# Tiles dealt in turn, the last chunk in pieces of 16 features, and last node groups of 3 and 2 tiles, in a two-layer graph network kernel

## The chip, the cores and the metric

The kernel runs on one core of one Trainium2 chip. The metric is the device time of one execution in microseconds (us), the median over several runs. Five engines work side by side: TensorE (PE, its weight loads are PEld), VectorE (DVE), ScalarE (ACT), GpSimd (POOL) and SyncE (SP), which here only issues DMAs. They meet only at semaphores, so each engine works off its own list of instructions in order.

## The reference

There are N = 3125 nodes with 48 features and 103125 edges, sorted by their destination. Cut to what matters:

```python
h = maximum(layernorm(x), 0)
m = relu(h[src] + edge_attr)                       # layer 0
x = x + (1 + eps) * h + segment_sum(m, dst)
h = maximum(layernorm(x), 0)
phi = h @ phi_w.T + phi_b                          # layer 1
e = (h[dst] - h[src]) @ theta_w.T + theta_b + phi[src]
x = x + segment_max(e, dst)                        # empty segments give 0
```

Layer 0 is a gather by src, an addition, and a segmented sum; layer 1 is a gather from a table that is a product of h and the weights, and a segmented maximum.

## The kernel before, in words

**Edges.** Each of the 128 partitions holds a run of 806 successive edges, cut into 26 chunks of T = 31. In each chunk the rows of the table of nodes for the first Q = 16 edges of each partition are fetched by TensorE, and those of the other G = 15 by GpSimd with one indirect DMA each from a copy of the table in DRAM (L427, 390 in a layer).

**TensorE's fetch.** The table of 25 tiles of 128 nodes stands in `parts` twice, as a rounded part and a rest, for precision. The tiles form H = 5 groups of Z = 5. A one-hot matrix for each group is compared out of keys (DVE makes groups 0 to 2 at L758, ACT groups 3 and 4 at L501 and L506), and 160 matmuls of 240 columns in a chunk (L1050), in NS = 4 passes j, give for each edge the five candidates of its row within a group. DVE then picks one of the five with predicated copies by three bit masks (L802, `pick`). Before, group h is made of tiles 5h to 5h+4; keys and masks are computed from src with shifts and a multiplication.

**The scan.** ACT writes messages with time innermost (`fill_msg`, L547), DVE scans them in NF = 3 pieces of 16 features (L765), ACT unpacks them (L537) and SP stores them to `scan_d` (L326). This is pipelined over chunks. The last chunk is cut at CUT = 25 edges: the first 25 go through message, scan, unpacking and store, then the last TB = 6.

**Between the layers.** When the scan is stored, GpSimd fetches the row at each node's last edge, one indirect DMA per tile (L468, 25). DVE works in groups NODES of 5, 5, 5, 5, 4 and 1 tiles: segment sum to x, layer norm (L993 to L723), with the square root on ACT (`root`, L482). PE transposes (L1099), ACT copies (`copy_transposed`, L662), PE multiplies by the weights (L1108), ACT copies the table (`copy_tables`, L668 and L669) and casts it to `parts` (L488), DVE takes the rest (L727) and ACT casts that too. SP stores the table (L307), and GpSimd begins layer 1 only when all of it has landed. The order on ACT and PE is written out by hand. The same fetch of last rows follows layer 1, then the result goes out.

**The prologue.** SP loads inputs, DVE makes the keys, which go to DRAM and come back broadcast (L298), and the layer norm of x gives the first table in two groups FIRST of 15 and 10 tiles. Layer 0's first indirect DMA waits for both stores of the table.

While layer 0 runs, ACT also makes `rowsel` (`select_rows`, L602 to L606, in blocks of 11, 11 and 3 tiles) and PE and ACT count rows with it (`find_row`, L1034, and `count_row`).

The last lines of GpSimd's list show what both ends of a layer wait for:

```python
pool.wait_ge(edges_in, 64)
for L in range(2):
    pool.wait_ge(table_out[L], 16 * len((FIRST, NODES)[L]))
    for k in range(CHUNKS):
        gather_chunk(L, k)
```

Of the kernel before, what the change touches and what calls it, by code (L numbers as in the profile page):

```python
# [5 lines left out]
P = 128  # L6
# [13 lines left out]
def gnn_two_layer_kernel(nc, x, src, src_cols, dst, edge_attr, eps, theta_t, theta_b, phi_t, phi_b, out):  # L20
# [28 lines left out]
    assert A == Z * H and Z * D <= SLOT and 13 * (A - 1) >> 6 == H - 1  # L49
# [12 lines left out]
    NODES = [(h * Z, (h + 1) * Z) for h in range(H - 1)] + [(A - Z, A - 1), (A - 1, A)]  # L62
# [3 lines left out]
    HALF = COLS // 2  # L66
    assert A < CHUNKS
# [4 lines left out]
    with ExitStack() as ctx:  # L72
# [20 lines left out]
        parts = sb("parts", [P, H, SPLITS, Z * D], F32R)  # L93
# [61 lines left out]
        edges_in = sem("edges_in")  # L155
# [20 lines left out]
        consts_ready = sem("consts_ready")  # L176
        squares_ready = sem("squares_ready")
# [28 lines left out]
        unpacked = [sem(f"unpacked{L}") for L in range(2)]  # L206
        cum_mm = sem("cum_mm")
# [36 lines left out]

        def of_tiles(n, a, b):

            if a % Z == 0 and b % Z == 0:
                return parts[:, a // Z:b // Z, n, :]
            return parts[:, a // Z, n, a % Z * D:(a % Z + b - a) * D]

        def side_by_side(tile, a, b):
            if a % Z == 0 and b % Z == 0:
                return tile[:, a:b, :].rearrange("p (h z) f -> p h (z f)", z=Z)
            return tile[:, a:b, :].rearrange("p a f -> p (a f)")
# [9 lines left out]
        low_i, high_i = as_int(msg), as_int(state[1])  # L264
# [11 lines left out]
        block_i, group_i = (as_int(v)[:, 0:CHUNKS * Q].rearrange("p (k q) -> p k q", q=Q) for v in (msg, state[1]))  # L276

        @block.sync
        def _(sp):
# [7 lines left out]
            def load_edges(tile, v):  # L287
                head = v[0:(P - 1) * COLS].rearrange("(p t) -> p t", p=P - 1)
                sp.dma_start(tile[:, 0:LAST], full_cols(v)).then_inc(edges_in, 16)
                sp.dma_start(tile[0:P - 1, LAST:COLS], head[:, LAST:COLS]).then_inc(edges_in, 16)  # L290

            load_edges(src_i, src)
# [22 lines left out]
            store_table(0, hid, *FIRST[1], 2)  # L315
            for s in range(2):
                load_attr(s, s)
# [6 lines left out]
            def store_chunk(L, k, s, t0=0, t1=T, more=0):  # L324
                sp.wait_ge(unpacked[L], k + 1 + more)
# [148 lines left out]
        def _(act):  # L474
# [89 lines left out]
            def chunk(L, k, s, r, nexts, first=False):  # L564
# [19 lines left out]
                if L == 0 and first:  # L584
                    select_rows()
# [563 lines left out]
```

## Time and profile before

| | |
|---|---|
| Median of 3 runs | 1111.01 us (1110.2 to 1111.8) |
| The profiled execution's own time | 1108.91 us |
| Its span, first to last instruction | 1106.9 us |
| Mean granted TensorE clock | 0.946 of full speed |
| PE busy | 1000.3 us (90%), 8580 matmuls |
| DVE busy | 960.1 us (87%) |
| ACT busy | 807.3 us (73%) |
| POOL busy | 798.9 us (72%), 861 instructions |
| DMA | 111.41 MB, mean 101 GB/s |

Busy time is the sum of an engine's instructions, without the time in which it issues DMAs or waits. PE is the busiest engine by this, but a busy share doesn't tell which engine sets the time in a stage; for that the chain of waits and the order of time are read. In a row of the order of time the first two numbers are the start and the length in us; a bracket at its end tells for how long the engine had been idle and what ended that.

### The profile page before, as it was taken

Reading aid. Unit: us, or ns where it says so; the run is one execution under the profiler, and the core shown is the slowest. Engines: PE = TensorE matmul, PEld = TensorE weight load, DVE = VectorE, ACT = ScalarE, POOL = GpSimd, SP = SyncE. Lnnn points to the kernel's source line nnn. Section 1 sums busy time; section 2 is a strip of 40 time slices with the busy share of each in tenths; the row PEclk is TensorE's granted clock in tenths of the full one; section 3 lists DMA queues with packets and bytes.
Section 4 is the critical chain, followed back from the end, with each engine's and each line's share of the span. In section 5 each row is a group of like instructions: output and inputs, shape, how many; then the busy total and the mean of one; then the engine's idle time right before and its main releaser. Section 6 shows DMA issues by size and latency. Waiting matters only on the chain.

```text
span 1106.9 us, 22701 instructions
## 1 busy us (share of the span) xinstructions
PE 1000.3 (90%) x8580; PEld 990.8 (90%) x8580; DVE 960.1 (87%) x1401; ACT 807.3 (73%) x630; POOL 798.9 (72%) x861
## 2 busy tenths in 40 slices
PE   1999999999999999994689999999999999999940
PEld 1999999999999999994689999999999999999940
DVE  8899999999999999987758989988998989889742
ACT  4889898988888988885255777767787778768620
POOL 5777777777777777774747777777777777777745
PEclk9999999999999999997569999998999999999955
DMA  7153534353444353542122333333333333323222
GB/s 193 40 168 99 164 103 159 103 159 110 152 110 152 101 160 95 162 117 65 24 48 68 86 94 85 94 85 94 85 94 85 94 85 94 85 79 81 74 46 32
DMA packets 73291, 111.41 MB, mean 101 GB/s; under 512 B 29138, under 2 KB 62770, under 8 KB 73264
## 3 DMA queue, kind: packets, MB, share of 16 engines
q1 hardware_dynamic: 46512, 90.64, 23.5%
q0 software_dynamic: 26752, 20.45, 13.1%
q8 instruction: 12, 0.20, 0.1%
q14 instruction: 15, 0.12, 0.0%
HBM read 69.37 MB, written 41.65 MB: 100 GB/s over the span
## 4 chain that ended last, share of the span: by engine, by line
POOL 37%; PE 35%; issue 16%; ACT 6%; DVE 4%; DMA 1%; POOLq 0%; ACTq 0%; DVEq 0%
PE banks L1050 34%; POOL attr L427 33%; POOL val L468 4%; ACT gap L501 2%; ACT onehot L506 2%; DVE state L765 1%; ACT msg L547 1%; PE banks L1034 1%; DMA val<-scan_d,end_i 0%; DVE onehot L758 0%; DVE banks L802 0%; ACT rows L604 0%; ACT rows L602 0%; ACT banks L554 0%; ACT signed L495 0%
## 5 line engine op out<-in xcount | busy, mean ns | idle before, releaser
L1050 PE MATMUL banks<-parts,onehot 128*128 128x240 f32 x8320 | 958.6, 278 | 36.3 <-DVE onehot L758 22.5
L1050 PEld LDWEIGHTS banks<-parts,onehot 128*128 128x128 f32 x8320 | 952.1, 191 | 39.7 <-issue 19.3
L427 POOL DMA_INDIRECT attr<-table_d,src_i x390 | 368.1, 944 | 130.6 <-issue 118.5
L427 POOL DMA_INDIRECT gat<-table_d,src_i x390 | 368.7, 945 | 129.1 <-issue 118.5
L758 DVE TENSOR_SCALAR onehot<-keyraw,level 128x2052 fp32r<-128x2052 f16 x156 | 365.6, 2344 | 9.0 <-DVE attr L815 6.6
L537 ACT COPY rows<-state 128x1488 f32<-128x1488 f32 (+1 forms) x52 | 152.7, 2937 | 126.2 <-DVE state L765 117.0
L802 DVE COPY_PREDICATED banks<-mine,banks 128x384 f32<-128x384 uint8 (+1 forms) x416 | 189.7, 456 | 28.6 <-PE banks L1050 15.0
L547 ACT ACTIVATE msg<-attr 128x1488 f32<-128x1488 f32 (+1 forms) x52 | 154.1, 2963 | 79.1 <-DMA attr<-table_d,src_i 59.5
L501 ACT ACTIVATE gap<-keyraw,below 128x2052 f16<-128x2052 f16 x104 | 208.6, 2006 | 1.7
L506 ACT ACTIVATE onehot<-gap 128x2052 fp32r<-128x2052 f16 x104 | 199.4, 1918 | 1.7
L765 DVE TENSOR_TENSOR_SCAN state<-banks,msg 128x512 f32<-128x512 f32 (+1 forms) x156 | 178.3, 1198 | 1.8
L802 DVE COPY_PREDICATED attr<-mine,banks 128x192 f32<-128x192 uint8 x208 | 78.7, 378 | 7.2
L468 POOL DMA_INDIRECT val<-scan_d,end_i x50 | 48.9, 979 | 38.2 <-issue 25.9
L815 DVE TENSOR_TENSOR attr<-banks,attr 128x192 f32<-128x192 f32 x104 | 37.1, 357 | 3.6
L817 DVE COPY attr<-banks 128x192 f32<-128x192 f32 x104 | 37.1, 357 | 3.6
L771 DVE COPY msg<-state 128x48 f32<-128x48 f32 x50 | 12.3, 247 | 31.0 <-ACT msg L547 31.0
L541 ACT ACTIVATE banks<-same 128x496 f32 (+2 forms) x52 | 30.4, 585 | 0.1
L495 ACT ACTIVATE signed<-banks,node 128x403 bf16<-128x403 f32 x50 | 30.0, 600 | 0.0
L827 DVE TENSOR_TENSOR attr<-banks,gat 128x720 f32<-128x720 f32 (+2 forms) x27 | 23.6, 873 | 4.2 <-DMA gat<-table_d,src_i 3.7
L482 ACT ACTIVATE nstat<-nstat,ln_eps 128x5 f32<-128x5 f32 (+4 forms) x8 | 2.4, 300 | 33.0 <-DVE nstat L717 33.0
L1080 PE MATMUL banks<-carry,fixsel 128*128 128x49 f32 x100 | 21.8, 414 | 0.6 <-DVE carry L963 0.6
L1080 PEld LDWEIGHTS banks<-carry,fixsel 128*128 128x128 f32 x100 | 21.5, 332 | 0.9 <-DVE carry L963 0.9
(144 smaller groups left out, 234.4 us busy)
## 6 DMA issues: line engine op xcount, KB each, us to landing
scan_d<-rows SPq DMA_DIRECT2D x50, 744.0 KB, 3.4
keyraw<-key_d SPq DMA_DIRECT2D x52, 513.0 KB
attr<-in_edge_attr_dram SPq DMA_DIRECT2D x24, 744.0 KB, 4.5
gat<-table_d,src_i POOLq DMA_INDIRECT x390
attr<-table_d,src_i POOLq DMA_INDIRECT x390, 2.5
scan_d<-rows SPq DMA_DIRECT2D x2, 600.0 KB
val<-scan_d,end_i POOLq DMA_INDIRECT x50, 2.5
attr<-in_edge_attr_dram SPq DMA_DIRECT2D x1, 651.0 KB, 4.8
```

Of the source, the lines that this page charges most:

```text
L427: nc.gpsimd.indirect_dma_start(out=to[:, t, :], out_offset=None, in_=table_d[L].ap(), in_offset=bass.IndirectOffsetOnAxis(ap=src_i[:, of:o ...
L468: nc.gpsimd.indirect_dma_start(out=val[:, a, :], out_offset=None, in_=scan_d[L].ap(), in_offset=bass.IndirectOffsetOnAxis(ap=end_i[:, a:a ...
L501: nc.scalar.activation(gap[:].rearrange("p (r c) -> p r c", r=KROWS), keys_of(s), ACT.Abs, bias=below[:, h:h + 1]).then_inc(gap_made, 1)
L506: nc.scalar.activation(onehot[s][:, h, :], gap[:], ACT.Relu, bias=1.0, scale=-1.0).then_inc(onehot_act[L], 1)
L537: nc.scalar.copy(rows[s][:, t0:t1, :], tile[:, :, 1:t1 - t0 + 1].rearrange("p f t -> p t f")).then_inc(unpacked[L], 1)
L547: nc.scalar.activation(to[:, :, 1:t1 - t0 + 1].rearrange("p f t -> p t f"), attr[s][:, t0:t1, :], ACT.Relu if L == 0 else ACT.Copy).then_i ...
L758: nc.vector.tensor_scalar(onehot[s][:, h, :], keys_of(s), level[:, h:h + 1], None, ALU.is_equal).then_inc(onehot_dve[L], 1)
L765: nc.vector.tensor_tensor_scan(to[:, n * w:(n + 1) * w], keep_part, msg_part[:, n * w:(n + 1) * w], 0.0, *scan_ops(L)).then_inc(scanned[L], 1)
L802: return nc.vector.copy_predicated(to, mine[s][:, bit, q0:q0 + n].unsqueeze(2).to_broadcast([P, n, width * D]), ps[:, 0:n, a * D:b * D])
L815: nc.vector.tensor_tensor(own, ps[:, 0:n, 0:D], own, ALU.add).then_inc(psum_read[0], 1)
L1050: last_one = nc.tensor.matmul(ps_gat[j % 2][:, o, 0:Z * D], onehot[s][:, h, q * P:(q + 1) * P], parts[:, h, n, :], start=(h == 0 and o % 2 ...
L1080: last_one = nc.tensor.matmul(ps_fix[:, a // FB, o:o + D + 1], fixsel[:, a * P:(a + 1) * P], carry[:], start=True, stop=True)
```

## The change

Six things are changed; `parts`, the order of tiles and the node groups are shared by several.

1. Tiles are dealt in turn: group h now holds tiles h, h+5, h+10, h+15 and h+20. `parts` is laid out as rest/part, tile, feature, and a matmul's moving operand is `parts[:, n, h:A:H, :]`, five runs of 48. Keys and masks come from src by comparisons and a rounded division. PE's first matmul of a layer waits for all casts of the table.
2. In the prologue the layer norm is interleaved over its two groups, its square is moved to ACT, and SP loads dst and the second chunk's keys behind the stores of the table.
3. `rowsel` is made in two steps: one block ahead of the first chunk's message, the others behind it; PE's first four looped chunks are written out so that they wait for one block only.
4. The last chunk's message, scan and unpacking go in pieces of 16 features; DVE unpacks the third piece and the last 6 edges. `find_ends` comes behind the last scan.
5. NODES is 5, 5, 5, 5, 3 and 2 tiles.
6. On ACT the order of square roots, copies and casts between the layers is new, and the casts of the rests come last.

```diff
-    NODES = [(h * Z, (h + 1) * Z) for h in range(H - 1)] + [(A - Z, A - 1), (A - 1, A)]
+    NODES = [(h * Z, (h + 1) * Z) for h in range(H - 1)] + [(A - Z, A - 2), (A - 2, A)]
...
-        parts = sb("parts", [P, H, SPLITS, Z * D], F32R)
+        parts = sb("parts", [P, SPLITS, A, D], F32R)
...
-            load_edges(dst_i, dst)
             sp.wait_ge(key_out, 16)
-            for s in range(2):
-                load_key(0, s, s)
+            load_key(0, 0, 0)
...
             store_table(0, hid, *FIRST[0], 1)
             store_table(0, hid, *FIRST[1], 2)
+            load_edges(dst_i, dst, dst_in)
+            load_key(0, 1, 1)
...
-                for n, (t0, t1) in enumerate(((0, CUT), (CUT, T))):
-                    store_chunk(L, CHUNKS - 1, 1, t0, t1, n)
+                sp.wait_ge(unpacked[L], CHUNKS - 1 + NF - 1)
+                sp.wait_ge(unpacked_dve[L], 1)
+                store_chunk(L, CHUNKS - 1, 1, 0, CUT)
+                sp.wait_ge(unpacked_dve[L], 2)
+                store_chunk(L, CHUNKS - 1, 1, CUT, T)
...
-            pool.wait_ge(edges_in, 64)
+            pool.wait_ge(src_in, 48)
...
+            def square(n, a, b):
+                act.wait_ge(centred, n)
+                nc.scalar.activation(hid[:, a:b, :], cen[:, a:b, :], ACT.Square).then_inc(squared, 1)
...
                 if L == 0 and first:
-                    select_rows()
+                    select_rows(0, 1)
                 picks_done(L, k, s, r)
                 fill_msg(L, msg, s)
...
+                if L == 0 and first:
+                    select_rows(1, BLOCKS)
...
-                fill_msg(L, by_time(msg[:].rearrange("p f t -> p (f t)")[:, 0:D * (CUT + 1)], CUT + 1), s, 0, CUT)
-                if L == 0:
-                    count_row(k - 1, 1)
-                unpack(L, NF * (k + 1), s, r, by_time(state[1][:].rearrange("p f t -> p (f t)")[:, 0:D * (CUT + 1)], CUT + 1), 0, CUT)
+                act.wait_ge(scanned[L], NF * k)
+                msg_a, state_a = (by_time(v[:].rearrange("p f t -> p (f t)")[:, 0:D * (CUT + 1)], CUT + 1) for v in (msg, state[1]))
+                kind = ACT.Relu if L == 0 else ACT.Copy
+                def fill_part(to, f0, f1, t0, t1):
+                    nc.scalar.activation(to[:, f0:f1, 1:t1 - t0 + 1].rearrange("p f t -> p t f"), attr[s][:, t0:t1, f0:f1], kind
+                                         ).then_inc(last_msg[L], 1)
+                for n in range(NF):
+                    fill_part(msg_a, n * FT, (n + 1) * FT, 0, CUT)
...
-                fill_msg(L, by_time(msg_b, TB + 1), s, CUT, T)
-                unpack(L, NF * (k + 1) + 1, s, r, state_b, CUT, T)
+                fill_part(by_time(msg_b, TB + 1), 0, D, CUT, T)
+                act.wait_ge(stored[L][s], 16 * (r + 1))
+                for n in range(NF - 1):
+                    act.wait_ge(scanned[L], NF * k + n + 1)
+                    f0, f1 = n * FT, (n + 1) * FT
+                    nc.scalar.copy(rows[s][:, 0:CUT, f0:f1], state_a[:, f0:f1, 1:CUT + 1].rearrange("p f t -> p t f")
+                                   ).then_inc(unpacked[L], 1)
...
             root_of(0)
             copy_transposed(0)
-            root_of(1)
-            copy_tables(0)
-            root_of(2)
-            copy_transposed(1)
-            root_of(3)
-            for g in range(1, len(NODES)):
-                if g + 1 < len(NODES):
-                    copy_transposed(g + 1)
-                copy_tables(g)
-                cast_part(1, g - 1, 1, cen, *NODES[g - 1])
-                root_of(g + 3)
-            cast_part(1, len(NODES) - 1, 1, cen, *NODES[-1])
+            for g in range(3):
+                root_of(g + 1)
+                copy_table(g)
+                copy_own(g)
+                copy_transposed(g + 1)
+            cast_rest(0)
+            root_of(4)
+            copy_table(3)
+            copy_transposed(4)
+            root_of(5)
+            copy_own(3)
+            copy_transposed(5)
+            copy_table(4)
+            copy_own(4)
+            copy_table(5)
+            copy_own(5)
+            for g in range(1, 6):
+                cast_rest(g)
...
-                for j in range(2, NS):
-                    pick(L, k, s, j, r)
+                pick(L, k, s, 2, r)
                 if L == 0:
                     add_gathered(k, s, r, 0, G - TB).then_inc(added, 1)
+                pick(L, k, s, 3, r)
+                if L == 0:
                     dve.wait_ge(added, k + 1)
                     all_summed(k)
-                scan_features(L, state_a, keep_a, msg_a, CUT)
-                if L == 0:
-                    add_gathered(k, s, r, G - TB, G).then_inc(summed, 1)
-                    find_ends()
+                    add_gathered(k, s, r, G - TB, G).then_inc(summed, 1)
...
+                for n in range(NF):
+                    dve.wait_ge(last_msg[L], n + 1)
+                    nc.vector.tensor_tensor_scan(flat_a[:, n * w:(n + 1) * w], keep_a, msg_a[:, n * w:(n + 1) * w], 0.0,
+                                                 *scan_ops(L)).then_inc(scanned[L], 1)
+                carry_over(L, k + 1, NF * CHUNKS, msg_b, state_a[:, :, CUT], TB)
+                dve.wait_ge(stored[L][s], 16 * (r + 1))
+                f0 = (NF - 1) * FT
+                nc.vector.tensor_copy(rows[s][:, 0:CUT, f0:D], state_a[:, f0:D, 1:CUT + 1].rearrange("p f t -> p t f")
+                                      ).then_inc(unpacked_dve[L], 1)
...
-                        if j == 0 and first:
-                            pe.wait_ge(part_cast[L][SPLITS - 1], parts_until(L, h))
+                        if j == 0 and first and h == 0:
+                            pe.wait_ge(part_cast[L][SPLITS - 1], len((FIRST, NODES)[L]))
...
-                                    ps_gat[j % 2][:, o, 0:Z * D], onehot[s][:, h, q * P:(q + 1) * P], parts[:, h, n, :],
+                                    ps_gat[j % 2][:, o, 0:Z * D], onehot[s][:, h, q * P:(q + 1) * P], parts[:, n, h:A:H, :],
```

PE's own order between the layers is not touched: from g = 1 on it transposes group g+1 and then multiplies group g.

The list of SP's DMAs in the prologue, before, from the store of the keys to the two stores of the table (`state` holds dst for the time being):

```order
L294 DMA key_d<-rows 128x806
L289 DMA state<-in_dst_dram 128x763
L290 DMA state<-in_dst_dram 127x43
L298 DMA keyraw<-key_d 128x3x684 x2
L307 DMA table_d<-hid 128x15x48
L307 DMA table_d<-hid 128x10x48
```

And the same stretch now:

```order
L300 DMA key_d<-rows 128x806
L304 DMA keyraw<-key_d 128x3x684
L311 DMA table_d<-hid 128x15x48
L311 DMA table_d<-hid 128x10x48
L294 DMA state<-in_dst_dram 128x763
L296 DMA state<-in_dst_dram 112x43
L296 DMA state<-in_dst_dram 15x43
L304 DMA keyraw<-key_d 128x3x684
```

Dst and the second load of keys stood ahead of the table's stores, and now stand behind them.

ACT's list in layer 0's last chunk, before (`msg` and `state` are the first 25 edges, `val` and `state_b` the last 6):

```order
L493 COPY rowno<-banks 128x1
L495 ACTIVATE signed,signs<-banks,node 128x403
L547 ACTIVATE msg<-attr 128x25x48
L495 ACTIVATE signed,signs<-banks,node 128x403
L537 COPY rows<-state 128x1200
L547 ACTIVATE val<-attr 128x6x48
L537 COPY rows<-state_b 128x288
```

And now:

```order
L508 COPY rowno<-banks 128x1
L510 ACTIVATE signed,signs<-banks,node 128x403 x2
L651 ACTIVATE msg<-attr 128x25x16 x3
L651 ACTIVATE val<-attr 128x6x48
L665 COPY rows<-state 128x25x16 x2
```

The message of the last six edges moved ahead of the unpacking, and two of the four pieces of unpacking left ACT for DVE.

ACT's list between the layers, before, from the transposed copy of group 2 (`nstat` rows are the square roots of groups 4 and 5, `attr` rows the transposed copies, `cen`, `hid` and `parts` of 240 columns the tables and casts of a group of five):

```order
L662 COPY attr<-banks 48x640
L668 COPY cen<-banks 128x240
L669 COPY hid<-banks 128x240
L488 CAST parts<-cen 128x240
L488 CAST parts<-val 128x240
L482 ACTIVATE nstat<-nstat,ln_eps 128x4
L662 COPY attr<-banks 48x640
L668 COPY cen<-banks 128x240
L669 COPY hid<-banks 128x240
L488 CAST parts<-cen 128x240
L488 CAST parts<-val 128x240
L482 ACTIVATE nstat<-nstat,ln_eps 128x1
```

And now, from the same copy of group 2 (the first `nstat` row is group 3's, then come group 4 with 3 tiles and group 5 with 2):

```order
L694 COPY attr<-banks 48x640
L493 ACTIVATE nstat<-nstat,ln_eps 128x5
L703 COPY cen<-banks 128x240
L707 COPY hid<-banks 128x240
L503 CAST parts<-cen 128x240
L694 COPY attr<-banks 48x640
L503 CAST parts<-val 128x240
L493 ACTIVATE nstat<-nstat,ln_eps 128x3
L703 COPY cen<-banks 128x240
L694 COPY attr<-banks 48x384
L493 ACTIVATE nstat<-nstat,ln_eps 128x2
```

Group 4's root stood ahead of the table copy of group 2 and now stands behind it; group 5's stood ahead of the table copy of group 3 and stands behind it too.

## Rows read from the trace of the kernel before

**Rows 1.** The page's chain that ended last, by engine.

```profile
POOL 37%; PE 35%; issue 16%; ACT 6%; DVE 4%; DMA 1%; POOLq 0%; ACTq 0%; DVEq 0%
```

**Rows 2.** The page's groups of instructions: busy, mean ns, idle before and releaser.

```profile
L427 POOL DMA_INDIRECT attr<-table_d,src_i x390 | 368.1, 944 | 130.6 <-issue 118.5
L427 POOL DMA_INDIRECT gat<-table_d,src_i x390 | 368.7, 945 | 129.1 <-issue 118.5
```

**Rows 3.** Order of time (start, us, engine, line), layer 0's end and first fetch.

```profile
508.25 0.94 POOL L427 DMA_INDIRECT gat<-table_d,src_i  x1 [0.30 <-issue]
511.75 2.46 ACT L547 ACTIVATE msg<-attr 128x1200 f32<-128x1200 f32 x1 [4.89 <-DVEq L832]
514.49 2.85 DVE L765 TENSOR_TENSOR_SCAN state<-banks,msg 128x416 f32<-128x416 f32 x3
517.37 2.45 ACT L537 COPY rows<-state 128x1200 f32<-128x1200 f32 x1 [2.73 <-DVE state L765]
521.61 0.71 ACT L537 COPY rows<-state_b 128x288 f32<-128x288 f32 x1 [1.17 <-DVE state_b L927]
524.86 1.07 POOL L468 DMA_INDIRECT val<-scan_d,end_i  x1 [12.21 <-DMA scan_d<-rows]
```

**Rows 4.** Busy time in a stretch of chunk 2: span, PE, PEld, DVE, ACT, POOL.

```profile
66.30:84.60 18.30, 18.30 (x166) 18.24 (x165) 17.70 (x25) 15.99 (x15) 14.03 (x15) 1.00 0.46 134
```

**Rows 5.** Order of time in the prologue.

```profile
3.94 0.74 DVE L743 TENSOR_SCALAR state<-rows 128x806 int32<-128x806 int32 x1
6.47 1.00 DVE L747 TENSOR_TENSOR rows<-state,msg 128x806 f16<-128x806 int32 x1
7.39 0.90 DVE L713 TENSOR_REDUCE nstat<-xin 128x15 f32<-128x720 f32 x1
12.70 4.94 SPq L307 DMA_DIRECT2D table_d<-hid  x2
16.29 0.66 DVE L723 SCALAR_TENSOR_TENSOR hid<-cen,nstat 128x480 f32<-128x480 f32 x1
22.01 1.06 POOL L427 DMA_INDIRECT gat<-table_d,src_i  x1 [10.58 <-DMA table_d<-hid]
```

**Rows 6.** The stores of the table in the first 30 us, issue to landing.

```profile
DMA to landing us min/median/max: 4.2/5.7/7.2
```

**Rows 7.** Order of time, chunks 0 and 1 of layer 0.

```profile
26.55 23.69 PE L1050 MATMUL banks<-parts,onehot 128*128 128x240 f32 x198 [0.20 <-DVE onehot L758]
51.66 2.96 ACT L547 ACTIVATE msg<-attr 128x1488 f32<-128x1488 f32 x1
60.17 6.22 PE L1050 MATMUL banks<-parts,onehot 128*128 128x240 f32 x40 [2.30 <-DVE attr L815]
```

**Rows 8.** Order of time, layer 1's last chunk and first fetch.

```profile
1059.94 2.44 ACT L537 COPY rows<-state 128x1200 f32<-128x1200 f32 x1 [3.16 <-DVE state L765]
1062.28 0.71 ACT L547 ACTIVATE val<-attr 128x288 f32<-128x288 f32 x1
1067.40 0.94 POOL L468 DMA_INDIRECT val<-scan_d,end_i  x1 [11.31 <-issue]
```

**Rows 9.** Order of time, two copies with a stride and one without.

```profile
34.40 0.74 ACT L554 COPY banks<-attr 128x720 f32<-128x720 f32 x1
72.87 0.21 DVE L771 COPY msg<-state 128x48 f32<-128x48 f32 x1
546.07 0.36 ACT L668 COPY cen<-banks 128x240 f32<-128x240 f32 x1 [1.72 <-PE banks L1108]
```

**Rows 10.** Order of time, between the layers, group 3 to the end.

```profile
552.40 0.41 DVE L993 TENSOR_TENSOR val<-val,has 128x240 f32<-128x240 f32 x1 [2.54 <-DMA val<-scan_d,end_i]
557.12 2.29 PE L1108 MATMUL banks<-wcat,attr 65*128 65x96 f32 x10
560.17 0.30 ACT L482 ACTIVATE nstat<-nstat,ln_eps 128x4 f32<-128x4 f32 x1 [3.16 <-DVE nstat L717]
567.53 0.21 ACT L668 COPY cen<-banks 128x48 f32<-128x48 f32 x1
569.48 0.94 POOL L427 DMA_INDIRECT attr<-table_d,src_i  x1 [12.04 <-DMA table_d<-cen]
```

**Rows 11.** Order of time, the last group's result.

```profile
1100.83 0.21 DVE L1024 TENSOR_TENSOR val<-val,hid 128x48 f32<-128x48 f32 x1
```

More of the change, by code:

```diff
@@ L48, in gnn_two_layer_kernel @@
     QW = KROWS * KROW
-    assert A == Z * H and Z * D <= SLOT and 13 * (A - 1) >> 6 == H - 1
+    assert A == Z * H and Z * D <= SLOT
     DH = 3
@@ L206, in gnn_two_layer_kernel @@
         unpacked = [sem(f"unpacked{L}") for L in range(2)]
+        last_msg = [sem(f"last_msg{L}") for L in range(2)]
+        unpacked_dve = [sem(f"unpacked_dve{L}") for L in range(2)]
         cum_mm = sem("cum_mm")
@@ L929, in last_chunk @@
                 dve.wait_ge(scanned[L], NF * CHUNKS + 1)
+                nc.vector.tensor_copy(rows[s][:, CUT:T, :], state_b[:, :, 1:TB + 1].rearrange("p f t -> p t f")
+                                      ).then_inc(unpacked_dve[L], 1)
+                if L == 0:
+                    find_ends()
             def find_ends():
@@ L995, in _ @@
                 layernorm_relu(g + 3, a, b).then_inc(hid_ready, 1)
-                if g > 1:
+                if g in (2, 3):
                     take_rest(1, g - 2, cen, *NODES[g - 2])
-            for g in range(len(NODES) - 2, len(NODES)):
+            for g in range(2, len(NODES)):
                 take_rest(1, g, cen, *NODES[g])
@@ L1027, in _, with find_row @@
         def _(pe):
-            def find_row(k, half):
-                pe.wait_ge(rowsel_ready, 1)
+            def find_row(k, half, blocks):
+                pe.wait_ge(rowsel_ready, blocks)
                 pe.wait_ge(row_read, 2 * k + half + 1)
@@ L1034, in find_row, with gather_chunk @@
                 nc.tensor.matmul(ps_row[:, 0:HALF], sel, dst_c[:, cols], start=True, stop=True).then_inc(row_mm, 1)
-            def gather_chunk(L, k, s, first=False):
+            def gather_chunk(L, k, s, first=False, blocks=BLOCKS, looks=(1, NS - 1)):
                 for j in range(NS):
@@ L1054, in gather_chunk @@
                     last_one.then_inc(groups_done[L], 1)
-                    if L == 0 and not first and j in (1, NS - 1):
-                        find_row(k - 1, int(j > 1))
-            def parts_until(L, h):
-                return sum(a < (h + 1) * Z for a, _ in (FIRST, NODES)[L])
+                    if L == 0 and not first and j in looks:
+                        find_row(k - 1, int(j == looks[1]), blocks)
             def layer(L):
                 gather_chunk(L, 0, 0, True)
-                with pe.Fori(0, PAIRS - 1) as i:
+                for k in range(1, 5):
+                    gather_chunk(L, k, k % 2, blocks=1)
+                with pe.Fori(2, PAIRS - 1) as i:
                     for d in range(2):
                         gather_chunk(L, 2 * i + 1 + d, 1 - d)
-                gather_chunk(L, CHUNKS - 1, 1)
+                gather_chunk(L, CHUNKS - 1, 1, looks=(0, 2))
             def stitch(L):
```

164 lines of the change are left out of this document (94 added, 70 removed).

## The prediction, made before the changed kernel ran

> **What bounds the kernel now.** I read the chain of waits first, then the groups of instructions, then the order of time at both ends of each layer. PE is busiest, but the chain spends more on POOL than on PE, and 16% on issue [rows 1], which is the gap between POOL's indirect DMAs. Each of the 390 in a layer takes 0.945 us, and nearly all idle time before them is issue, 118.5 us or 0.30 each [rows 2]. So POOL hardly ever waits once it has begun: 15 of them are 15 x 1.249 = 18.73 us a chunk. PE's free pace is 18.3 us a chunk [rows 4], 0.4 below. From 22.01 us [rows 5] 389 steps of 1.25 lead to 508.25 [rows 3], and from 569.48 [rows 10] to 1055.2. Time is thus four things: when POOL begins layer 0, twice 487 us of indirect DMAs, what lies between the last one of layer 0 and the first of layer 1 (508.25 to 569.48), and what follows 1055.2. An edit counts only if it moves one of these.
>
> **Part 1, POOL's start.** Keys: before, five DVE operations from 3.94 to 7.47 [rows 5]. Now three; at 0.74, 0.6 and 1.0 they end near 6.35, so 1.1 are saved. Layer norm: before, 7.39 to 12.68 for 15 tiles and to 16.95 for 10 (the last operation 16.29 + 0.66), with a take_rest of 0.9 in it. At 0.90 for 720 columns and 0.66 for 480, DVE now does centring (to 8.2, then 9.55), two sums of squares (to 11.1), and two scalings (to 12.3 and 13.2). ACT's two squares, about 0.8 and 0.6 as contiguous copies [rows 9], lie beside DVE's centring and first sum. The second store of the table is issued at 13.2, not 16.95: 3.75 earlier. Those stores took 4.2 and 7.2 us to land [rows 6]; the one of 7.2 was queued behind two broadcasts of keys and dst, of which dst and one broadcast are now behind it. I take 4.2 as before and 0.25 for the shorter queue: POOL starts 4.0 earlier, at 18.0. Bounds: 4.6 with a quick landing, and 1.5 if the first store's 7.2 us stays (12.3 + 7.2 = 19.5, and the second right behind).
>
> Does PE follow? Its first matmul now waits for all casts, near 18.7, and the two rests that DVE takes after its first one-hot (0.9 + 0.66) cost the other one-hots nothing net. The first pass needs ACT's last one-hot, near 24.6; before, the row at 26.55 begins with group 2 of that pass [rows 7], so it ended near 29.3. Now it ends near 25.5, 3.8 earlier. Chunk 0's message waited behind three blocks of rowsel until 51.66 and held up PE until 60.17, and the 40 matmuls behind that hole took 6.22 instead of 4.6 [rows 7]. Now one block is ahead; two are behind (6.3 us on ACT), and what is late next is ACT's one-hot of group 4 for chunk 2, due near 65.0 where PE would come at 62. Before, PE reached that point at 69.95; with 1.6 for a slow stretch after the hole PE gains about 3.4. Is that enough? PE's free run would have ended layer 0 at 66.23 + 24 x 18.32 = 506 or so, in the trace it ended at 509 since POOL paced it. 506.6 - 3.4 = 503.2 against 509.1 - 4.0 = 505.1: POOL still paces it, with 1.9 us to spare. Writing out four of PE's chunks and comparing masks differently lies under these waits and counts nothing. **Term: -4.0 (1.5 to 4.6).**
>
> **Part 2, layer 0's last chunk.** Before: message 511.75 to 514.2, three scans to 517.34, unpacking to 519.8, then the message, scan and unpacking of six edges to 522.3, and POOL at 524.86 [rows 3]. A message piece has 400 elements. From 2.46 for 1200 and 0.71 for 288 ACT's strided work costs 0.17 + 1.9 ns an element, so 0.93. The first piece starts 0.5 earlier, since one addition of 0.6 moved ahead of the last pick. On the clock of before: pieces end 512.15, 513.05, 514.0, the small message 514.7; the scans at 0.95 each end 513.15, 514.1, 515.05; ACT's two unpackings end 515.65 and 516.6. DVE carries over (515.35), copies piece three, scans six edges (0.86) and copies 288. DVE's strided copy has one near row, 48 elements in 0.21, as quick as contiguous ones of that size [rows 9]; 0.16 + 1.05 ns an element gives 0.58 and 0.46. At ACT's rate both copies would be 0.9 and 0.7. So the second store goes out at 517.4 (to 518.0), not at 522.35. The first, of 600 KB, goes out at 516.65, not 519.85, and its landing then becomes the limit: POOL at 521.0, **3.9 earlier (3.2 to 4.6)**. find_ends now behind the scan ends at 518.7, under the landing.
>
> The Trainium skill, SBUF — State Buffer, section "Door 1: The DMA port swizzle", says that SBUF is read in lines of 16 bytes and that each access to a new line pays. By that rule DVE's copies would pay as ACT's do, 0.6 us more in each layer, and POOL still waits for the first store; the DVE row of 0.21 speaks against it, at 48 elements only.
>
> **Part 3, between the layers.** POOL's 25 fetches move 3.9 earlier, so group 3's rows land at 548.5, not 552.40 [rows 10]. But ACT's new order costs some of that. Group 3's scaled rows: DVE took 3.6 from its start to 556.0; now 552.65, since ACT's root of group 3 stands behind the table of group 1 (0.5). PE transposes group 3 (1.05 until the multiply can start), then multiplies group 2, 2.29 [rows 10], to 556.1. Only then can ACT copy table 2 and its own rows and cast (0.8 together), copy transposed group 3 (0.6), cast rest 0 (0.3) and take the root of group 4: at 557.8, to 558.1. DVE has had the squares of that group since 555.15, so it waits 2.7 us where it waited 0.4 before; the root stood at 560.17 there [rows 10]. Group 4 is ready at 558.7. DVE's five passes over group 5 (1.75) end at 560.45, but its root stands behind table 3, so behind transpose 4 (0.75) and multiply 3 (2.3) to 561.8: root 562.5, group 5 ready 563.35. Transpose and copy 1.0, multiplies 4 and 5 (6 and 4 matmuls of 0.23) to 566.2, table 5 at 566.3, not 567.53 [rows 10]. The store's issue and landing stay (567.7 to 569.48), so layer 1 starts at 568.25 on the old clock, **1.2 earlier (0 to 2.5)** instead of 3.9. Without the group sizes it would be less: the group of 2 saves transposing and copying behind the group of 4.
>
> PE begins layer 1 when all rests are cast, 568.35, not 566.66; PE then has 11 us of slack on POOL's pace (1041 free against 1052), so nothing of it shows.
>
> **Part 4, layer 1's last chunk.** The same pieces: before, unpacking at 1059.94, the small message only at 1062.28 and POOL at 1067.40 [rows 8]. The first message starts at 1054.3 as before (no addition here). Scans end at 1058.2, ACT's two unpackings at 1060.3, DVE's last copy at 1060.5. The first store goes out 2.1 earlier than 1062.4, the second 4.0 earlier than 1064.9. By the 5.0 us from first store to POOL's start the gain is 2.1, by the 2.5 from the second 4.0; the queue was not full, so I take **3.2 (2.1 to 4.0)**.
>
> **Part 5, the end.** The last rows land as before relative to POOL's start. Two tiles instead of one cost 3 x 0.05 more after it, but DVE is no longer busy with group 4 (it was until 1100.0); last result 1100.9 for 1101.04 [rows 11]. SP issues three DMAs, not two, 0.35. **Term: +0.2.**
>
> **Sum.** 4.0 + 1.2 + 3.2 - 0.2 = 8.2. The profiled execution took 1108.9 (span 1106.9 and 2.0 around it), so 1100.7; the median of the runs is 2.1 above that, so 1111.0 - 8.2 = **1102.8 us**.
>
> **Rivals.**
> A, the strided moving operand makes each matmul slower. No matmul of before reads five runs of 48 with gaps. ACT reading runs of 48 with gaps of 48 needs 0.36 for 240 [rows 9], no more than contiguous, which speaks against it; ACT's single-element strides, at 1.9 ns instead of 1.0, for it. The point where it decides is low: PE has 1.9 us to spare over 4160 matmuls in layer 0, 0.46 ns each, and about 8 us in layer 1, 1.9 ns. At 5 ns each the layers are 18.9 and 13 us longer: 1102.8 + 32 = 1135, slower. It needs 2.4 ns to eat the gain.
> The page above has a reading of this too: runs of 48 cross lines no more often than a contiguous read, so by it the stride is free.
> B, the prologue's stores land late: the DMA queue, not the layer norm, sets POOL's start. For it the 7.2 us of the first store; against it 894 KB taken from ahead of it. Gain 1.0 to 1.5 there: 1105.5.
> C, ACT's new order doesn't hold up DVE, and the gather's 3.9 and the 2.4 of the smaller last group both come through: 5 more, 1097.8. For it: group 4 was never late before. Against: the order of instructions.
> D, the pieces gain only their first store's 2.1 to 3.2, since stores land late and copies by DVE are slow, and part 3 passes none of it on: 1105.3.
>
> **How the numbers follow.** Forecast 0.53, A 0.10, B 0.15, C 0.10, D 0.12. A measurement tells from no change what is over 0.2%, 2.2 us. All but A are beyond that; of A 0.07 is slower, the rest is split. With a little from B and D at their worst: faster 0.87, same 0.05, slower 0.08. The forecast's own range is 1099.5 to 1106.5, from the bounds of the terms; with part of B, C and D 1098 to 1107.5, leaving out A and half of C.
>
> **What would show it.** POOL's first indirect DMA at 18.0 and unbroken steps of 1.25; the first fetch of last rows 12.7 us behind layer 0's last indirect DMA (16.6 before) and 9.1 behind layer 1's (12.2 before); DVE's reciprocals of groups 4 and 5 waiting 2 to 3 us for ACT; layer 1's first indirect DMA 60.0 behind layer 0's last (61.2 before). It is wrong if a chunk in mid-layer takes more than 18.8 us, if POOL waits for anything but issue, or if those reciprocals don't wait.

## The result and the profile after

The changed kernel takes 1103.28 us (median of 4 runs, 1102.46 to 1104.79) beside 1110.61 for the kernel before; the ratio is 0.9938, with a 95% interval of 0.9922 to 0.9954. Timed again with five runs it was 1103.87 (1101.84 to 1105.09) beside 1109.16, ratio 0.9946 (0.9933 to 0.9960). So 5 to 7 us went. The forecast was 1102.8 and 8.2 us less.

That near hit hides a miss. Time is read at six places of POOL's list, where the prediction put it. Row by row, before is [rows 5], [rows 3] twice, [rows 10], the row shown first here, and [rows 8]:

```profile
1055.15 0.94 POOL L427 DMA_INDIRECT attr<-table_d,src_i  x1 [0.30 <-issue]
```

After, in the order of time (start and length in us, engine, line; in the bracket how long the engine had been idle, and what ended that):

```profile
17.88 1.06 POOL L438 DMA_INDIRECT gat<-table_d,src_i  x1 [6.71 <-DMA table_d<-hid]
504.63 0.94 POOL L438 DMA_INDIRECT gat<-table_d,src_i  x1 [0.30 <-issue]
520.86 2.42 POOL L479 DMA_INDIRECT val<-scan_d,end_i  x1 [11.82 <-DMA scan_d<-rows]
568.25 0.94 POOL L438 DMA_INDIRECT attr<-table_d,src_i  x1 [13.92 <-DMA table_d<-cen]
1054.40 0.95 POOL L438 DMA_INDIRECT attr<-table_d,src_i  x1 [0.30 <-issue]
1063.20 0.94 POOL L479 DMA_INDIRECT val<-scan_d,end_i  x1 [7.86 <-issue]
```

| Stretch | before | after | change | forecast |
|---|---|---|---|---|
| to layer 0's first indirect DMA | 22.01 | 17.88 | -4.13 | -4.0 |
| layer 0's 390, first to last (389 steps) | 486.24 | 486.75 | +0.51 | 0 |
| last one to first fetch of last rows | 16.61 | 16.23 | **-0.38** | **-3.9** |
| first fetch to layer 1's first indirect DMA | 44.62 | 47.39 | +2.77 | +2.7 |
| layer 1's 390, first to last | 485.67 | 486.15 | +0.48 | 0 |
| last one to first fetch | 12.25 | 8.80 | -3.45 | -3.2 |
| first fetch to the span's end | 39.5 | 39.8 | +0.3 | +0.2 |

The changes sum to -3.9, the difference of the two spans (1106.9 and 1103.0). Six of the seven rows are within about 0.5 us of the forecast; the third misses it by 3.5. Of the signs that the prediction named, the first indirect DMA (17.88 for 18.0), the unbroken steps, layer 1's first fetch (8.8 for 9.1) and the waiting reciprocals came; layer 0's first fetch (16.23 for 12.7) and the way from layer 0's last indirect DMA to layer 1's first (63.6 for 60.0) didn't. The profiled execution of the changed kernel was the slowest of its four, 1104.79, and that of before a quick one, which is why the spans differ by less than the medians.

Where did layer 0's last chunk lose its 3.5 us? PE's rows there, and ACT's that it waited for:

```profile
486.76 0.34 PE L1108 MATMUL banks<-dst_c,rowsel 128*128 128x403 f16 x1
486.80 5.12 PE L1124 MATMUL banks<-parts,onehot 128*128 128x240 f32 x40
494.43 0.16 PE L1107 MATMUL banks<-pidx_h,rowsel 128*128 128x1 f16 x1 [2.51 <-ACT signed L510]
494.48 10.85 PE L1124 MATMUL banks<-parts,onehot 128*128 128x240 f32 x80
491.06 2.78 ACT L565 ACTIVATE msg<-attr 128x1488 f32<-128x1488 f32 x1 [0.35 <-DVEq L896]
493.65 0.55 ACT L510 ACTIVATE signed<-banks,node 128x403 bf16<-128x403 f32 x1
```

The first pass of the last chunk is followed by a row search (L1107). It writes to the same bank (the buffer of a matmul's result) as the search before it, and may only write once ACT has counted that one. In ACT's list the count stands behind chunk 24's message: that began at 491.06, 0.35 us behind ACT's one-hots, and the count is done at 494.3, so PE stood for 2.5 us. Before, the same search stood a pass later, and the count, done at 498.1, was waiting for it:

```profile
497.47 0.56 ACT L495 ACTIVATE signed<-banks,node 128x403 bf16<-128x403 f32 x1
499.87 0.18 PE L1033 MATMUL banks<-pidx_h,rowsel 128*128 128x1 f16 x1
499.93 9.29 PE L1050 MATMUL banks<-parts,onehot 128*128 128x240 f32 x80
509.37 1.35 DVE L802 COPY_PREDICATED banks<-mine,banks 128x384 f32<-128x384 uint8 x3 [1.71 <-PE banks L1050]
```

And the 80 matmuls behind the hole took 10.85 us instead of 9.3. Busy time by stretch tells why (the span, then PE, PEld, DVE, ACT and POOL with their instructions, then the granted clock as a share of full speed; the last two numbers are DMA's):

```profile
490.80:494.40 3.60, 1.12 (x8) 0.93 (x9) 2.27 (x7) 3.34 (x4) 2.83 (x3) 1.00 0.53 166
494.40:496.00 1.60, 1.57 (x8) 1.60 (x9) 1.60 (x2) 0.01 (x1) 1.07 (x2) 0.50 0.13 21
496.00:505.00 9.00, 9.00 (x75) 9.00 (x74) 4.99 (x9) 5.30 (x9) 6.87 (x8) 0.90 0.36 106
```

PE was busy 1.12 us of 3.6, and then the clock was granted at 0.50, that is 1.2 GHz, with 8 matmuls in 1.6 us. Hole and clock together are 2.5 and 1.55 us, and PE ended the chunk 5.4 us behind the start of POOL's last indirect DMA instead of 1.0. DVE's last pick and all behind it follow:

```profile
510.16 1.35 DVE L866 COPY_PREDICATED banks<-mine,banks 128x384 f32<-128x384 uint8 x3 [2.34 <-PE banks L1124]
511.98 2.46 ACT L651 ACTIVATE msg<-attr 128x400 f32<-128x400 f32 x3 [5.73 <-DVEq L896]
516.16 0.56 DVE L994 COPY rows<-state 128x400 f32<-128x400 f32 x1
517.53 0.42 DVE L1000 COPY rows<-state_b 128x288 f32<-128x288 f32 x1
```

From the pick at 510.16 to the first fetch are 10.7 us; before it was 15.5 (509.37 to 524.86). So this path does what was forecast and more, but it begins later.

Between the layers the two reciprocals of DVE that the prediction named wait for ACT's roots, and the last table copy, of 2 tiles, is the counterpart of the one at 567.53 in [rows 10]:

```profile
558.35 0.18 DVE L767 RECIPROCAL nstat<-nstat 128x3 f32<-128x3 f32 x1 [2.85 <-ACT nstat L493]
562.82 0.17 DVE L767 RECIPROCAL nstat<-nstat 128x2 f32<-128x2 f32 x1 [2.34 <-ACT nstat L493]
566.08 0.24 ACT L703 COPY cen<-banks 128x96 f32<-128x96 f32 x1 [0.18 <-PE banks L1180]
```

### The profile page after: what moved, and what is told of

The parts are those of the page before. It is cut to its first block, busy times and chain, and to the rows that moved or that the text cites. A ratio compares the mean times of both kernels' runs of the same rounds, so it can differ in the third digit from the quotient of the medians.

```text
span 1103.0 us, 22625 instructions
## 1 busy us (share of the span) xinstructions
PE 1002.4 (91%) x8580; PEld 993.1 (90%) x8580; DVE 957.8 (87%) x1396; ACT 806.6 (73%) x636; POOL 800.8 (73%) x861
## 4 chain that ended last, share of the span: by engine, by line
POOL 66%; issue 23%; PE 5%; DVE 3%; DMA 2%; ACT 1%; POOLq 0%; DVEq 0%; ACTq 0%
POOL gat L438 32%; POOL attr L438 30%; PE banks L1124 4%; POOL val L479 4%; PE banks L1180 1%; DMA val<-scan_d,end_i 0%; DMA attr<-table_d,src_i 0%; DMA table_d<-hid 0%; DVE banks L866 0%; ACT msg L565 0%; DVE state L988 0%; DVE below L800 0%; PE banks L1171 0%; DMA gat<-table_d,src_i 0%; DVE state L830 0%
## 5 line engine op out<-in xcount | busy, mean ns | idle before, releaser
L555 ACT COPY rows<-state 128x1488 f32<-128x1488 f32 x50 | 148.4, 2967 | 124.0 <-DVE state L830 114.9
L565 ACT ACTIVATE msg<-attr 128x1488 f32<-128x1488 f32 x50 | 149.1, 2982 | 68.1 <-DMA attr<-table_d,src_i 41.4
L830 DVE TENSOR_TENSOR_SCAN state<-banks,msg 128x512 f32<-128x512 f32 x150 | 172.6, 1206 | 1.7
L836 DVE COPY msg<-state 128x48 f32<-128x48 f32 x50 | 12.6, 251 | 20.3 <-ACT msg L565 20.3
L1096 DVE TENSOR_TENSOR val<-val,cen 128x240 f32<-128x240 f32 (+2 forms) x6 | 2.3, 376 | 20.6 <-DMA val<-scan_d,end_i 20.6
```

The costliest lines, as they stand in the source:

```text
L555: nc.scalar.copy(rows[s][:, t0:t1, :], tile[:, :, 1:t1 - t0 + 1].rearrange("p f t -> p t f")).then_inc(unpacked[L], 1)
L565: nc.scalar.activation(to[:, :, 1:t1 - t0 + 1].rearrange("p f t -> p t f"), attr[s][:, t0:t1, :], ACT.Relu if L == 0 else ACT.Copy).then_i ...
L830: nc.vector.tensor_tensor_scan(to[:, n * w:(n + 1) * w], keep_part, msg_part[:, n * w:(n + 1) * w], 0.0, *scan_ops(L)).then_inc(scanned[L], 1)
```

## The experiments

**The yardstick.** The changed kernel itself.

> The changed kernel itself, timed beside the kernel before on this chip as the yardstick of the runs that follow. Expected 1103 us, ratio 0.9935. Its trace should show the same hole of TensorE in layer 0's last chunk: about 2.5 us idle behind the first pass, ended by ScalarE's row count, and the first fetch of last rows about 16.2 us behind layer 0's last indirect DMA.

Measured: 1103.87, and in its trace the hole is there again (2.55 us), first fetch 16.2 behind the last indirect DMA. The 389 steps of each layer took 486.06 and 485.78 us here, so the half microsecond more in the first trace belongs to that execution and not to the kernel. Its five runs spread over 3.3 us.

**The row searches back behind passes 1 and 3.** The changed kernel has its searches in the last chunk behind passes 0 and 2. This line of the change is missing from the diff as it is shown ahead, and the prediction had not priced it:

```diff
-                gather_chunk(L, CHUNKS - 1, 1, looks=(0, 2))
+                gather_chunk(L, CHUNKS - 1, 1)
```

> The changed kernel with TensorE's two row searches of the last chunk back behind its passes 1 and 3 instead of 0 and 2. Theory 1 (the early search makes TensorE wait for ScalarE's row count, 2.7 us, and the slow stretch after the hole costs 1.6 more): TensorE ends layer 0's last chunk 0.8 us behind GpSimd's last indirect DMA instead of 5.3, the first fetch of last rows comes 12.7 us behind it instead of 16.2, and the kernel takes 3.5 to 4 us less than the changed one, 1099.5. Rival (TensorE's free pace is the limit there, since GpSimd began earlier than TensorE could follow): TensorE still ends 4 us or more behind, and the time stays within 1 us of the changed kernel.

Measured: 1099.46 (1099.35 to 1099.78), 4.4 us less than the changed kernel, ratio to before 0.9913 (0.9899 to 0.9926). The hole is gone, and the runs spread over 0.4 us only. Order of time:

```profile
495.58 0.18 PE L1107 MATMUL banks<-pidx_h,rowsel 128*128 128x1 f16 x1
495.64 9.28 PE L1124 MATMUL banks<-parts,onehot 128*128 128x240 f32 x80
504.05 0.95 POOL L438 DMA_INDIRECT gat<-table_d,src_i  x1 [0.30 <-issue]
515.78 2.40 POOL L479 DMA_INDIRECT val<-scan_d,end_i  x1 [7.33 <-DMA scan_d<-rows]
```

80 matmuls take 9.28 us again, and the first fetch comes 11.73 behind the last indirect DMA, as by theory 1. The rival, that PE can't follow POOL, falls, since PE was back in step as soon as the wait was gone.

**The same edit on the kernel before.** It asks whether the hole needs anything else of the change.

```diff
-                gather_chunk(L, CHUNKS - 1, 1)
+                gather_chunk(L, CHUNKS - 1, 1, looks=(0, 2))
```

> The kernel before with one edit: TensorE's row searches of layer 0's last chunk behind passes 0 and 2, as in the changed kernel. Theory 1 (this edit alone makes TensorE wait for ScalarE's row count of the chunk before): a hole of 2.5 us behind the first pass of that chunk, slower matmuls behind it, the first fetch of last rows 20 to 21 us behind the last indirect DMA instead of 16.6, and 1113, 4 us more than before. Rival (the hole needs ScalarE's new last chunk): no hole, 1109.

Measured: 1114.12, ratio 1.0038 (1.0024 to 1.0051), slower by 4.2 us. One row of the search, the matmuls behind it, and the first fetch (508.51 was the last indirect DMA):

```profile
498.23 0.16 PE L1033 MATMUL banks<-pidx_h,rowsel 128*128 128x1 f16 x1 [2.50 <-ACT signed L495]
498.28 10.85 PE L1050 MATMUL banks<-parts,onehot 128*128 128x240 f32 x80
529.44 1.07 POOL L468 DMA_INDIRECT val<-scan_d,end_i  x1 [16.52 <-DMA scan_d<-rows]
```

The hole, the slow 80 and the 20.9 us are what was expected. The edit alone costs about what its undoing gains.

**ACT's roots of groups 4 and 5 earlier.**

```diff
             for g in range(3):
                 root_of(g + 1)
+                if g == 2:
+                    root_of(4)
                 copy_table(g)
                 copy_own(g)
                 copy_transposed(g + 1)
+            root_of(5)
             cast_rest(0)
-            root_of(4)
-            copy_table(3)
             copy_transposed(4)
-            root_of(5)
+            copy_table(3)
             copy_own(3)
```

> The changed kernel with ScalarE's roots of groups 4 and 5 ahead of the table copies of groups 2 and 3, and the transposed copy of group 4 and cast of rest 0 ahead of table 3. Theory 1 (VectorE waits 2.85 and 2.34 us for these roots and the tables follow one for one): both waits fall to 0.4, the last table copy comes 3 us earlier, and the kernel takes 3 us less than the changed one, 1100.3. Rival (TensorE's transposes and multiplies at half clock set the end of this stretch, whatever the roots do): VectorE's waits go, but the last table copy moves less than 1 us and so does the time.

Measured: 1100.85, 3.0 less than the changed kernel, ratio 0.9922 (0.9908 to 0.9935). The reciprocals of groups 4 and 5 wait 0.36 us each, and from the first fetch to layer 1 are 44.1 us instead of 47.3. The rival, PE's pace as the limit (its clock is granted at 0.50 in this stretch, before and after), falls.

**Both edits.**

> Both edits together. If they act on separate stretches of one chain through GpSimd the gains add: 6.5 to 7 us less than the changed kernel, 1096.5, ratio to the kernel before near 0.9875. If fetches arriving 3.5 us earlier find VectorE still busy with the first groups, 1 us of it is lost, 1097.5. If TensorE's pace were the limit at the end of layer 0, only the roots' 3 us would show, 1100.3.

Measured: 1096.58 (1096.27 to 1096.93), ratio 0.9886 (0.9870 to 0.9901). That is 7.3 us less than the changed kernel, the sum of the gains of 4.4 and 3.0 to within 0.1: the stretches lie one after the other on one chain. It is 12.6 us less than before and the best version here. Its rows:

```profile
550.76 0.18 DVE L768 RECIPROCAL nstat<-nstat 128x3 f32<-128x3 f32 x1 [0.36 <-ACT nstat L493]
557.82 0.24 ACT L703 COPY cen<-banks 128x96 f32<-128x96 f32 x1 [0.18 <-PE banks L1181]
560.00 0.94 POOL L438 DMA_INDIRECT attr<-table_d,src_i  x1 [10.71 <-DMA table_d<-cen]
```

The runs below start from the kernel with the row searches back (1099.46), since its times spread least.

**The prologue's queue as before.** Dst and both loads of keys again ahead of the table's stores:

```diff
+            load_edges(dst_i, dst, dst_in)
             sp.wait_ge(key_out, 16)
-            load_key(0, 0, 0)
+            for s in range(2):
+                load_key(0, s, s)
...
             store_table(0, hid, *FIRST[1], 2)
-            load_edges(dst_i, dst, dst_in)
-            load_key(0, 1, 1)
```

> The kernel with the row searches back behind passes 1 and 3 (1099.5), in which SP again loads dst and both chunks' keys ahead of the stores of the table. It tells how much of part 1's 4 us is the layer norm and how much the queue. If the queue (rival B's mechanism) matters as I priced it, 894 KB more ahead of the stores: the first indirect DMA at 20 to 21 instead of 18.0 and the time 2 to 3 us longer, 1102. If only the layer norm matters: at 18.0 to 18.5, and the same time.

Measured: 1101.72 (1101.37 to 1103.94), 2.3 longer. The first indirect DMA, and the landings of the table's two stores:

```profile
20.49 1.06 POOL L438 DMA_INDIRECT gat<-table_d,src_i  x1 [9.31 <-DMA table_d<-hid]
DMA to landing us min/median/max: 6.3/6.6/6.8
```

And the landings in the changed kernel's first 30 us:

```profile
DMA to landing us min/median/max: 3.8/4.0/4.2
```

So of the 4.1 us of part 1 the layer norm with the keys gives 1.5 by itself and the shorter queue the other 2.6, and a store behind that queue takes 2.6 us more to land. Rival B's mechanism is real, and its 1.5 is what comes with the old queue; it didn't show in the changed kernel since the change moved the loads.

**The last chunk whole.** Message and unpacking in one piece each, in ACT's order of before, in both layers. DVE's two unpackings go back to ACT too (not shown), so this prices the pieces and the sharing out together:

```diff
-                for n in range(NF):
-                    fill_part(msg_a, n * FT, (n + 1) * FT, 0, CUT)
+                fill_part(msg_a, 0, D, 0, CUT)
+                act.wait_ge(stored[L][s], 16 * (r + 1))
+                act.wait_ge(scanned[L], NF * (k + 1))
+                nc.scalar.copy(rows[s][:, 0:CUT, :], state_a[:, :, 1:CUT + 1].rearrange("p f t -> p t f")
+                               ).then_inc(unpacked[L], 1)
...
-                    dve.wait_ge(last_msg[L], n + 1)
+                    dve.wait_ge(last_msg[L], 1)
```

> The kernel with the row searches back behind passes 1 and 3 (1099.5), in which the last chunk's message goes whole and ScalarE unpacks whole and in the order of before, in both layers. By part 2 and 4 the pieces are worth 3.9 (3.2 to 4.6) and 3.2 (2.1 to 4.0) up to the first fetch of last rows. In layer 0 the first fetch should come at 15.6 to 16.2 us behind the last indirect DMA instead of 11.7, in layer 1 at 12.2 instead of 8.7, so 1107 if every part passes through the stretch between the layers. Rival D (landings set the pace, the pieces gain little): 1102 or less.

Measured: 1106.53 (ten runs), ratio to before 0.9976 (0.9966 to 0.9985), 7.1 more than with pieces. Its first fetches:

```profile
520.97 2.17 POOL L478 DMA_INDIRECT val<-scan_d,end_i  x1 [11.21 <-DMA scan_d<-rows]
1067.05 0.94 POOL L478 DMA_INDIRECT val<-scan_d,end_i  x1 [11.04 <-issue]
```

They are 15.63 behind layer 0's last indirect DMA (505.34) and 11.99 behind layer 1's (1055.06), where pieces have 11.73 and 8.70. Pieces and DVE's share are worth 3.9 and 3.3 us. Rival D falls.

**A contiguous moving operand.** It fetches other tiles than asked, so its result isn't the reference's.

```diff
-parts[:, n, h:A:H, :]
+parts[:, n, h * Z:(h + 1) * Z, :]
```

> The kernel with the row searches back (1099.5) whose gather matmuls read five neighbouring tiles, one run of 240, instead of five runs of 48; it fetches other tiles than asked, so its result isn't the reference's. Rival A was that the gaps cost: then 80 matmuls take less than the 9.15 us of the strided kernel. If the gaps are free, as I hold: the same 9.15 to within 0.02 and the same time, within 0.5 us.

Measured: 1099.58 beside 1099.46. The same 80 matmuls of chunk 3 in this kernel, and then in the strided one:

```profile
89.73 9.28 PE L1124 MATMUL banks<-parts,onehot 128*128 128x240 f32 x80
```

```profile
89.53 9.28 PE L1124 MATMUL banks<-parts,onehot 128*128 128x240 f32 x80
```

Five runs of 48 cost nothing that shows. Rival A falls.

**All of rowsel ahead of chunk 0's message.**

```diff
                 if L == 0 and first:
-                    select_rows(0, 1)
+                    select_rows(0, BLOCKS)
...
-                if L == 0 and first:
-                    select_rows(1, BLOCKS)
```

> The kernel with the row searches back (1099.5) in which all three blocks of rowsel are again made ahead of chunk 0's message. By part 1 TensorE then loses what it lost before, so its free run ends layer 0 at about 502.6 against 505 for GpSimd's pace: TensorE's free stretch grows or shrinks, layer 0's last indirect DMA stays at 504.1 and so does the time, within 1 us. Rival (TensorE's start sets layer 0's end): 3 us or more longer.

Measured: 1099.97, 0.5 more than 1099.46, with layer 0's last indirect DMA at 504.02 (504.05 with the split). The split is worth nothing that shows: PE's early chunks are off the chain.

**Last groups of 4 and 1.**

```diff
-[(A - Z, A - 2), (A - 2, A)]
+[(A - Z, A - 1), (A - 1, A)]
```

> The kernel with the row searches back behind passes 1 and 3 (1099.5) with last groups of 4 and 1 tiles instead of 3 and 2, all else as changed. In part 3 the group of 3 and 2 was to be the part that saves: a transposed copy and a multiply of 4 tiles stand behind group 4's late root instead of 3. Group 4's root waits for table 2 either way, so layer 1's first indirect DMA should come 0.3 to 1 us later and the time be 1100. If the sizes do nothing while ScalarE's roots pace the groups: within 0.2 of 563.1 and 1099.5.

Measured: 1100.26, 0.8 more. But the kernel before, timed beside each, was 0.7 higher here too (1109.88 for 1109.16), and the ratios are 0.9914 and 0.9913. Layer 1's first indirect DMA is 47.66 behind the first fetch; with groups of 3 and 2 and the same order on ACT that was 47.28 to 47.63 in seven traces. No gain of the group sizes shows; it is 0.4 us at most.

**DVE's fixsel behind the carries.** `fixsel` is the matrix with which PE brings the carries of the scan to the nodes that run over several partitions; DVE makes it by a comparison of 3200 columns. In the best version it runs beside POOL's first fetch of last rows, which takes 2.40 us:

```profile
515.41 1.88 DVE L1052 TENSOR_SCALAR fixsel<-fixsel,flag 128x3200 f32<-128x3200 f32 x1
515.85 2.40 POOL L479 DMA_INDIRECT val<-scan_d,end_i  x1 [7.32 <-DMA scan_d<-rows]
```

In the kernel before it ended at 524.04, ahead of the first fetch at 524.86, which took 1.07 [rows 3]. The prediction didn't price that the change brings the two together:

```profile
522.16 1.88 DVE L977 TENSOR_SCALAR fixsel<-fixsel,flag 128x3200 f32<-128x3200 f32 x1
```

The edit starts from the best version (1096.58).

```diff
-            stitch(0, select_carries)
+            stitch(0)
+            select_carries()
```

> The kernel with both edits (1096.6), with VectorE's comparison of 3200 columns (fixsel, 1.88 us) moved behind the copy of the carries. With it beside GpSimd's first fetch of last rows that fetch took 2.4 us instead of 1.06. If the two disturb each other, the first fetch falls to 1.1 here and another one beside the moved comparison grows. The corrections by TensorE start 1.9 us later, and so do VectorE's first groups; group 3, which waits for its rows, starts at most 1.3 earlier. Time: 1 us less to 1 us more.

Measured: 1097.68, 1.1 more, of which 0.7 is also in the kernel before beside it (ratios 0.9889 and 0.9886); in the trace the stretch from the first fetch to layer 1 is 1.0 longer. POOL's first and third fetch of last rows:

```profile
516.47 1.08 POOL L479 DMA_INDIRECT val<-scan_d,end_i  x1 [7.30 <-DMA scan_d<-rows]
519.12 2.16 POOL L479 DMA_INDIRECT val<-scan_d,end_i  x1 [0.30 <-issue]
```

And the comparison of 3200 columns that ran beside the third:

```profile
518.40 2.07 DVE L1052 TENSOR_SCALAR fixsel<-fixsel,flag 128x3200 f32<-128x3200 f32 x1
```

In both places the indirect DMA beside it takes 1.2 to 1.3 us more, and moving it here doesn't help.

## Why the prediction was right or wrong, point by point

**What bounds the kernel** was right. POOL's 389 steps took 486.75 and 486.15 with nothing but issue between them, and each experiment that moved the time by 2 us or more moved POOL's list by about as much. The 389 steps differ by execution, from 486.05 to 487.28 in layer 0 over all these traces, without any other wait; what makes an execution slower there stays open.

**Part 1** came out right in its sum, 4.13 for 4.0, and wrong in its split, so the sum is partly luck. It put 3.75 on the earlier issue of the second store and 0.25 on the shorter queue. With the queue of before the same layer norm gives 1.5 us: an earlier store then just waits longer, 6.3 to 6.8 us instead of 4.2. The queue's part was mis-sized, 0.25 for 2.6; the lower bound of the term, 1.5, is what the old queue gives. That PE would not pace layer 0 held (its margin of 1.9 us was worked out from 506.6, where the sum shown gives 505.9), and a worse start for PE (rowsel whole) left POOL's last indirect DMA where it was.

**Part 2** is the step that failed: "POOL at 521.0, 3.9 earlier". That is on the clock of before; the row at 520.86 comes from a POOL that began 4.1 earlier, so it is 0.4 and not 3.9 of gain. The path from the last pick on was right, and short by a us: 4.9 from the 16.61 of before to the 11.73 without the hole, of which pieces and DVE's share are 3.9, and the other 1.0 (16.61 to 15.63) comes from what else the change does there. What failed stood one step ahead of it, "in the trace it ended at 509 since POOL paced it": the prediction took PE's end in the last chunk as unchanged and never priced the row searches that the change moves from passes 1 and 3 to 0 and 2. That moved wait took 2.5 us, and the clock granted at 0.50 behind it 1.55 more. On the kernel before it costs 4.2 us, undone in the changed kernel it gives 4.4 back.

DVE's strided copies were taken at 0.16 us + 1.05 ns an element, 0.58 and 0.46; they took 0.56 and 0.42. ACT's two copies of 400 elements took 0.93 each in the mean. The Trainium skill, SBUF — State Buffer, section "Door 1: The DMA port swizzle", has each access to a new line of 16 bytes pay. DVE's row does not show it: 400 elements with steps of 104 bytes take 0.56 us. ACT's copies agree with it, 0.93 us beside 0.74 for 720 neighbouring elements [rows 9].

**Part 3** was right to 0.1 us: 2.77 longer for 2.7. Each wait was where it was put, 2.85 and 2.34 us on DVE, and the roots moved ahead give 3.0 back. Rival C falls: DVE did wait, and even with the roots ahead the stretch is 44.1, 0.5 less than before, where C had 2.4 less by the smaller last group. The saving that the prediction gave to the group sizes doesn't show.

**Part 4** was right: 3.45 for 3.2, and the undoing costs 3.3. **Part 5** was right, +0.3 for +0.2.

Rival A's price was a little off: by its own margins the stride eats the gain at 2.2 ns a matmul, not 2.4.

That the forecast of 1102.8 stood so near the medians, 1103.28 and 1103.87, with a term of 3.5 us missing, was luck. It took its 8.2 from a median of 1111.0 for the kernel before. The gain was 7.3 us on the medians of the first comparison and 5.3 on those of the second, and 3.9 on the profiled executions. From the 1109.16 of before in the second comparison the same sum would have given 1101.0, 2.9 too low, which is most of the missing term.

The changed kernel's runs spread over 3.3 us and those of the version without the hole over 0.4, but the hole doesn't explain that. The kernel before with the same hole spreads over 1.1, and the version with the old queue, which has no hole, over 2.6. Part of it is in POOL's steps: layer 0's 389 took 486.05 us in the profiled execution of 1099.35, and 487.28 in the one of 1103.94 with the old queue. The cause stays open.

## What to carry to other kernels

When a change moves an instruction that shares a buffer with its predecessor, price the wait for the predecessor's reader, not just the instruction: here a search of 0.5 us cost 4.2 to 4.4. Follow the engine whose list drives all the rest (POOL here) from end to end, and give each stretch between its waits a row of its own, as sums can agree while a stretch is missed. And in an order written by hand, a short operation that another engine waits for (a root of 0.3 us) belongs ahead of copies that themselves wait for a slower third engine.

## What the runs showed of the hardware

- A hole in PE, with PE busy 1.12 us of 3.6, was followed by a granted clock of 0.50 for at least 1.6 us, and 80 matmuls took 10.85 us instead of 9.28. Four traces of three kernels show the hole, with 10.81 to 10.89 us for the 80.
- A long operation of DVE's slows POOL. An indirect DMA of POOL's takes 0.94 to 1.08 us by itself, and 2.16 to 2.42 beside DVE's comparison of 3200 columns. DVE's comparison took 1.88 us both alone and beside the first fetch, and 2.07 beside the third. The Trainium skill, GPSIMD Engine Reference, section "1. Specifications", has their SBUF interfaces shared, with contention when DVE's instruction runs in a 2-port mode or has two SBUF inputs. The runs agree that there is a price, 1.2 to 1.4 us; the comparison has one such input, and in which mode it ran no trace tells.
- DVE copied 400 elements with steps of 104 bytes in 0.56 us, 1.4 ns each with all costs, where its addition of 240 neighbouring columns took 0.41 us, 1.7 ns each [rows 10]. ACT paid for such steps: 0.93 us for 400, 2.3 ns each, beside 0.74 us for 720 neighbouring ones, 1.0 ns each [rows 9].
- Five runs of 48 with gaps as moving operand of a matmul took 9.28 us for 80, as one run of 240 did.
- Stores of 360 and 240 KB landed in 3.8 to 4.2 us, and in 6.3 to 6.8 us with dst and a second load of keys, 894 KB, put ahead of them.
